# Bf16 parts of the row maxima: from VectorE to GpSimd, in a fused attention block

## The diff under test

GpSimd takes over the two instructions that make the bf16 parts. It makes them for each half of the heads between its two selects of that half, and VectorE waits, before it overwrites the maxima, until the parts of the step before are made.

```diff
+            def maxima_parts(i, u, h):
+                b, p = 4 * i + u, u % 2
+                pool.wait_ge(s["max_done"], 4 * b + 2 * h + 2)
+                if due(2 * b + h - 1):
+                    pool.wait_ge(s["mT_done"], 2 * b + h - 1)
+                m = mx[:, h, :].rearrange("p (n c) -> p n c", n=2)
+                pool.nop(nofuse=True)
+                g.tensor_copy(mm_part(h, 0), m).then_inc(s["mhi"], 1)
+                pool.wait_ge(s["mhi"], 2 * b + h + 1)
+                g.tensor_tensor(mm_part(h, 1), m, mm_part(h, 0), ALU.subtract).then_inc(s["mm_ready"], 1)
...
 # GpSimd's step
                 if behind >= 1:
                     select(*later(i, u, -1), 0, 0)
+                if more >= 0:
+                    maxima_parts(i, u, 0)
+                if behind >= 1:
                     select(*later(i, u, -1), 0, 1)
                 if more >= 4:
                     modulate1(*later(i, u, 4))
...
                 if behind >= 1:
                     select(*later(i, u, -1), 1, 0)
+                if more >= 0:
+                    maxima_parts(i, u, 1)
+                if behind >= 1:
                     select(*later(i, u, -1), 1, 1)
...
 # VectorE
             def maxima(i, u, h):
                 b, p = 4 * i + u, u % 2
+                if due(2 * b + h - 1):
+                    dve.wait_ge(s["mm_ready"], 2 * b + h - 1)
...
 # VectorE's step
                     maxima(i, u, 0)
-                    maxima_high(i, u, 0)
                 if behind >= 2:
                     invert_sums(*later(i, u, -2))
-                if more >= 0:
-                    maxima_low(i, u, 0)
-                if behind >= 2:
                     divide(*later(i, u, -2))
...
                     maxima(i, u, 1)
-                    maxima_high(i, u, 1)
-                    maxima_low(i, u, 1)
```

More of the change, by code:

```diff
@@ L710, in maxima @@
                         .then_inc(s["max_done"], 1)
[L712 to L726, removed]
             def evacuate_T(i, u, w):
```

## What the kernel has to compute

```python
mod = silu(c) @ Wa + ba                       # one row per sequence, six vectors
sh1, sc1, g1, sh2, sc2, g2 = split(mod, 6)
y = layernorm(x) * (1 + sc1) + sh1
s = (y @ Wq)(y @ Wk).T / 3, causal mask       # per head, 128 x 128
x = x + g1 * (softmax(s) @ (y @ Wv) @ Wp + bp)
y = layernorm(x) * (1 + sc2) + sh2
x = x + g2 * (silu(y @ W1 + b1) @ W2 + b2)
```

## The kernel as it stood

| | |
|---|---|
| time, median of 3 runs | 384.5 us (383.16 to 385.22) |
| profiled execution | 382.87 us, span 381.2 us |
| busy share of the span | PE 85%, DVE 75%, POOL 71%, ACT 56% |
| 60 to 260 us, 27 steps by the 54 instructions of L733, two a step | 7.41 us a step |
| busy in these 200 us | DVE 182.4, PE 176.8, POOL 159.5, ACT 138.1 us |
| L718 and L725 (DVE) there, two of each a step | mean 284 and 433 ns |
| POOL L373 there, idle time before it, put down to DMA bcm | 24.6 us in 24 waits |
| PE L955 there, idle time before it, put down to POOL stack L409 | 18.2 us in 27 waits |
| granted TensorE clock there | 1.00 |

### One profiled run, no edit

How to read it: one execution, slowest core, us unless ns; L and a number is a source line. 1 busy time by engine, 2 the same in 40 slices (tenths; PEclk the granted TensorE clock), 3 DMA queues, 4 the chain that set the end, 5 groups by cost and what they waited for, 6 DMA issues and landing times. The chain is left out here.

```text
span 381.2 us, 13341 instructions
## 1 busy us (share of the span) xinstructions
PE 322.4 (85%) x4170; PEld 262.7 (69%) x4170; DVE 287.6 (75%) x739; ACT 213.5 (56%) x511; POOL 271.9 (71%) x636
## 2 busy tenths in 40 slices
PE   4256998898889889898888899887788899999996
PEld 0034676676667667666666676675467899999996
DVE  4558778999899889989999999899836545555452
ACT  3122575767667676767667676758338342443342
POOL 5265778878787887888788878855555877777760
PEclk9998599999999999999999999999799999999999
DMA  6660111121121113111111321202023545655542
GB/s 174 168 160 9 26 27 26 35 41 28 26 40 31 25 30 40 26 25 39 31 26 25 39 32 25 27 16 41 9 43 65 105 102 106 110 108 97 114 80 46
DMA packets 30746, 21.19 MB, mean 56 GB/s; under 512 B 4480, under 2 KB 30402, under 8 KB 30723
## 3 DMA queue, kind: packets, MB, share of 16 engines
q1 hardware_dynamic: 30722, 20.91, 28.6%
HBM read 18.16 MB, written 2.47 MB: 54 GB/s over the span
## 5 line engine op out<-in xcount | busy, mean ns | idle before, releaser
L549 ACT ACTIVATE P<-bank 128x512 f32<-128x512 f32 x128 | 73.4, 600 | 45.1 <-PE bank L1010 45.1
L708 DVE TENSOR_REDUCE mx<-bank 128x4 f32<-128x512 f32 x128 | 82.1, 683 | 6.9 <-PE bank L983 6.8
L418 POOL TENSOR_SCALAR_AFFINE_SELECT P<-P 128x512 f32<-128x512 f32 x128 | 78.9, 638 | 10.5 <-ACT P L549 9.9
L373 POOL TENSOR_TENSOR ts<-tn,bcm 128x144 f32<-128x144 f32 x64 | 31.6, 494 | 52.5 <-DMA bcm<-modulation 50.1
L955 PE MATMUL bank<-identb,stack 128*128 128x128 bf16 x512 | 41.9, 228 | 26.5 <-POOL stack L409 25.3
L612 ACT ACTIVATE hT<-bank,b1c 128x256 f32<-128x256 f32 (+1 forms) x80 | 36.7, 474 | 47.8 <-PE bank L1133 47.6
L955 PEld LDWEIGHTS bank<-identb,stack 128*128 128x128 bf16 x512 | 33.3, 102 | 35.1 <-POOL stack L409 33.0
L733 DVE COPY qkT<-bank 128x1024 bf16<-128x1024 bf16 x64 | 44.1, 689 | 5.0 <-PE bank L955 3.0
L1026 PE MATMUL bank<-P,vx 128*10 128x128 f32 x1024 | 38.4, 278 | 6.5 <-POOL P L418 3.7
L1145 PE MATMUL bank<-w,hT 128*128 128x144 f32 (+1 forms) x320 | 41.9, 286 | 0.0
L1145 PEld LDWEIGHTS bank<-w,hT 128*128 128x128 f32 (+1 forms) x320 | 40.2, 190 | 0.0
(11 more groups left out here) (124 smaller groups left out, 834.5 us busy)
## 6 DMA issues: line engine op xcount, KB each, us to landing
bcm<-modulation SPq DMA_DIRECT2D x64, 144.0 KB, 3.4
bcg<-modulation SPq DMA_DIRECT2D x64, 72.0 KB, 3.1
xr<-in_x SPq DMA_DIRECT2D x4, 576.0 KB, 5.6
out<-xr SPq DMA_DIRECT2D x16, 144.0 KB, 2.7
qkT<-mT SPq DMA_DIRECT2D x128, 2.0 KB
w<-in_L_cond_W SPq DMA_DIRECT2D x2, 288.0 KB
wa_a<-in_L_cond_Wa SPq DMA_DIRECT2D x1, 432.0 KB
modulation<-mod SPq DMA_DIRECT2D x2, 54.0 KB, 2.4
```

The costliest lines, as they stand in the source:

```text
L373: g.tensor_tensor(ts[p][:, :], tn[p][:, :], bcm[p][:, D:2 * D], ALU.mult).then_inc(s[scaled], 1)
L418: g.affine_select(out=part, in_=part, compare_op=ALU.is_ge, fill=0.0, base=0, pattern=[[0, HH // 2], [1, 128]], channel_multiplier=-1).the ...
L549: a.activation(P[h][:, n * HH // 2:(n + 1) * HH // 2, :], bank[ST_BANK[n]][:, :].rearrange("p (h t) -> p h t", t=128), ACT.Exp, scale=SCAL ...
L708: v.tensor_reduce(mx[:, h, n * HH // 2:(n + 1) * HH // 2], bank[k][:, :].rearrange("p (h t) -> p h t", t=128), AX.X, ALU.max)\
```

## On the chip

The edit cost 3.5% of the run time.

The changed kernel takes 397.5 us (median of 4 runs, 396.17 to 399.64); the kernel before takes 384.1 us beside it. The ratio is 1.0353, 95% interval 1.0297 to 1.0409: slower by 3.5%. Its profiled execution has a span of 395.5 us, against 381.2 us.

The account below looks back on a forecast made before the run. The prediction took a ring through GpSimd's modulation and its DMA row to bound the attention steps: 8.2 us instead of 7.41, 27 trips x 0.8 = 21.6 us more, giving 406 us, between 396 and 414.

Parts of the forecast that it names:

- the ring: Attention steps: modulation, select, second half's parts, transpose, evacuation, placement, row issue and landing, one trip a step, 8.2 us.
- VectorE's relief: Attention steps: two copies and two subtractions leave VectorE, 1.43 of 6.75 busy us a step, mostly hidden.
- The length of a trip: Modulation to next modulation in the attention steps: 7.9 us of durations plus 0.3 us estimated, 8.2 us.
- hand-overs: Between engines along the trip: an estimated 0.3 us that the summed durations leave out.
- The landing: Modulation row's DMA, from the sync engine's issue to its landing: 3.4 us of the trip.
- The sum: Attention steps that still modulate ahead: 8.2 us instead of 7.41, 27 trips x 0.8 = 21.6 us lost.
- The last four steps: End of the attention steps, where no modulation runs ahead: VectorE's gain is not hidden there; no size given.
- The way to the other side: Row lands earlier or placements shorten, ring below about 7.1 us: about 0.35 us a step gained, some 373 us; faster 0.09.

## Review

### Why the prediction held, and which of its steps did not

The main cause of the 13 us: the change closes a ring through GpSimd, TensorE, ScalarE, the sync engine and its DMAs. The parts of the second half of the maxima now stand on GpSimd behind a modulation that waits for a DMA row; the sync engine issues that row only after it has placed those same parts of the step before. One trip takes 7.8 to 7.9 us and is made once a step, which had taken 7.45 us. (The attention stage has one step per sequence; steps are measured from 4 to 28, 24 of them, by the start of the gate row that the sync engine issues once in each.) What shows it: with the row issued one step earlier and every added instruction kept on GpSimd, the kernel took 384.5 us instead of 397.5. With only the second half's parts on GpSimd, the half that is in the ring, it took 395.5 us; with only the first half's, 388.8 us.

- **The ring, its links and the direction: right.** The prediction named the order on GpSimd, the row behind the second placement, and VectorE's relief hidden behind both. The time, 397.5 us, lies in the range of 396 to 414 us, near its low end; 406 was expected.
- **The length of a trip: too long.** The prediction summed 7.9 us from the durations and added an estimate of 0.3 us for hand-overs. The trip in the trace after is 7.80 us without the addition. The hand-overs were mostly in the durations already, and one link was too long: from the end of the subtraction to the end of ScalarE's evacuation it took 0.83 us before, where ScalarE had another copy ahead of it (161.73 to 162.03 us), and 0.58 us after. The landing went the other way, 3.62 us from the row's issue to the modulation's start where 3.4 had been put in.
- **The sum: twice what the steps lost.** 8.2 less 7.41 us gave 0.8 us for each of 27 trips, 21.6 us. The steps 4 to 28 lost 0.39 us each (7.84 less 7.45), 9.3 us, which would be 10.5 us for 27 trips. A difference of two nearly equal times doubles with an error of 0.4 us in one of them. Without the added 0.3 us the same sum gives some 398 us.
- **The last four steps: wrong.** There, without modulations ahead, VectorE's relief was to show. The stretch from step 28 to the MLP became 2.6 us longer, 46.65 instead of 44.01 us. In the last step GpSimd waits 1.44 us for the maxima before it can make the first half's parts, with the MLP's first modulation behind them; with only the first half's parts on GpSimd this wait was 0.28 us and the stretch was still 2.35 us longer than before, so most of the loss there has no shown cause.
- **The first steps: a term that the sum lacked.** Step 4 started 2.1 us later than before. In step 0 the first half's parts stood on GpSimd behind its split of the MLP weights, and TensorE waited 1.13 us for them. With the row issued early and the parts still on GpSimd the first gate row was late too (44.8 against 43.7 us), but by step 4 that was made up (67.3 against 67.6 us); that the ring is what kept the delay in the changed kernel is likely and not shown.
- **Luck in the total.** The sum had neither the 2.1 nor the 2.6 us. Without these 4.7 us the time would have been some 393 us, below the range: its terms missed in opposite directions, and that the time lies in the range is in part luck.
- **The way to the other side: its condition came true in a run, its time did not.** The prediction said that without the ring VectorE's relief of 1.43 us a step would show in part, for some 373 us. With the ring cut the time was 384.5 us, the same as with the parts on VectorE and the same early row (385.0 us); in the 24 steps the relief was worth 0.15 us each (7.43 against 7.58 us, one profile of each). VectorE was the fullest engine, but it did not set the step: a second ring did, from the transposes of k through their evacuation, an addition, statistics, the residual subtraction and GpSimd's split to the transposes of q. When the residual subtraction alone was put before the addition and the statistics, the kernel with the parts on GpSimd and the early row fell to 375.6 us.
- **After both rings: the parts belong on VectorE.** With both moves the kernel took 370.1 us with the parts on VectorE and 375.6 us with them on GpSimd. I had expected the reverse. GpSimd is then 95% busy and almost without waits, which suggests that it is the tighter of the two; this was not tested. In the profiled executions the steps carry 1.8 of the 3.7 us between them, and the stretches ahead of step 4 and behind step 28 the rest.

What stays open: how much of the 2.1 us ahead of step 4 stays because of the order in step 0, what costs 1.4 to 2.6 us behind step 28 in every one of the kernels with parts on GpSimd and the row issued late, and how much of the 5 us with the first half's parts alone on GpSimd is its order in the steps; none of these was tried.

### What to carry to other kernels

Before an instruction is moved to an in-order engine, follow its result until it comes back to that engine: if something ahead of its new place waits for what the result releases, the move closes a ring, and where the ring is longer than what held the step before, the step takes the ring's length. Here that was 7.8 us a step while no engine was busier than 86% of the time. An idle gap that costs nothing now, here 1.1 us before each modulation, can show where such a ring will close, and its cure is often an earlier issue: here the DMA row one step ahead was worth 13 us. The Trainium skill has this as a rule (DMA: Bandwidth & Descriptors, "Rules for kernel authors": issue the DMA early, wait on its semaphore late), and the runs agree once the ring is closed; in the kernel before, the same early issue brought nothing (385.0 against 383.9 us). And an engine's relief counts in full only if its instructions lie on what sets the step: here, with the row issued early, 1.43 us a step off VectorE brought 0.15 us a step in the profiles and nothing in the whole time.

### What the runs showed of the hardware

- GpSimd was on average the faster engine for these tiny instructions: 194 and 210 ns for the copy and the subtraction on 128x8, against means of 284 and 433 ns on VectorE in the kernel before. The Trainium skill (GPSIMD Engine Reference, "Key points") says that for elementwise work VectorE is about twice as fast; at eight elements a partition the means of this case's traces show otherwise, though VectorE's shortest of each (0.17 us from 60 to 260 us) were shorter than GpSimd's means.
- VectorE's own time for the same subtraction varied in the kernel before, from 0.17 to 0.55 us between 60 and 260 us. In its timeline:

```profile
250.92 0.17 DVE L725 TENSOR_TENSOR mm<-mx,mm 128x8 bf16<-128x8 f32 x1
...
255.30 0.50 DVE L725 TENSOR_TENSOR mm<-mx,mm 128x8 bf16<-128x8 f32 x1
```

What makes it long was not isolated.
